# Row statistics of eight norms moved between layers, one power for the rms norm, and another order of the first loads

## The diff under test

The statistics tiles become global (`row_stats`, `row_mean_var`, `row_var_eps`, `row_rstd`). A class `RowStats` takes them in the layer that adds to x last, after the addition, batch by batch or four at a time; GpSimd takes the power of the first 12 batches in that layer too. `layernorm` then does the power of the last four only. Scales of the rms norm are made with one power from the variance; its input is a layer norm, so its mean square is var / (var + eps). `layernorm` has four PSUM banks in place of two and one buffer for all 16 batches. At the start only x and a small group (the identity and the exponents) are waited for; the first norm takes its own statistics, while the queue of loads waits for the others and issues the next.

```diff
+class RowStats:
+
+    KNOWN = 12
+
+    def __init__(self, nc, m, new_semaphore, tag):
+        self.nc, self.m = nc, m
+        self.measured = new_semaphore(f"{tag}_rows_measured")
+        self.combined = new_semaphore(f"{tag}_rows_combined")
+        self.eps_added = new_semaphore(f"{tag}_rows_eps_added")
+
+    def take(self, dve, first, last):
+        m = self.m
+        for b in range(first, last):
+            self.nc.vector.bn_stats(m["row_stats"][:, b, :], m["x"][:, b, :]).then_inc(self.measured, 1)
+        dve.wait_ge(self.measured, last)
+        for b in range(first, last):
+            self.nc.vector.bn_aggr(m["row_mean_var"][:, b, :], m["row_stats"][:, b, :]).then_inc(self.combined, 1)
+
+    def scale(self, pool, first, last, rms=False, step=1):
+        m, h = self.m, slice(first, last)
+        grow, eps = (1.0 + RMS_EPS, RMS_EPS * LN_EPS) if rms else (1.0, LN_EPS)
+        self.nc.gpsimd.tensor_scalar(m["row_var_eps"][:, h], m["row_mean_var"][:, h, 1], grow, eps, ALU.mult, ALU.add) \
+            .then_inc(self.eps_added, 1)
+        pool.wait_ge(self.eps_added, step)
+        return self.nc.gpsimd.tensor_tensor(m["row_rstd"][:, h], m["row_var_eps"][:, h], m["minus_half"][:, h], ALU.pow)
+
+    def scale_known(self, pool, rms=False):
+        pool.wait_ge(self.combined, self.KNOWN)
+        self.scale(pool, 0, self.KNOWN, rms)
+
+
...
+def layernorm(nc, m, tag, known=RowStats.KNOWN, rms_gain=None, keep=None, meanwhile=None):
     with cleared_semaphores(nc) as new_semaphore, ExitStack() as ctx:
+        xn = keep
+            xn = ctx.enter_context(nc.sbuf_tensor(f"{tag}_xn", [P, B, D], F32))
+        flipped = [ctx.enter_context(nc.psum_tensor(f"{tag}_flipped{i}", [P, 4, S], F32)) for i in range(NCH)]
+        row_stats = RowStats(nc, m, new_semaphore, tag)
+        rstd_made, xn_made, xn_flipped, xnT_stored = sem("rstd_made"), sem("xn_made"), sem("xn_flipped"), sem("xnT_stored")
         block = ctx.enter_context(nc.Block())
+        late = [(known, B)] if known else [(0, 8), (8, B)]
+        @block.sync
+        def _(sp):
+            if meanwhile is not None:
+                meanwhile(sp)
         @block.vector
         def _(dve):
+            if not known:
+                for i in range(NCH):
+                    row_stats.take(dve, 4 * i, 4 * i + 4)
+            for b in range(B):
+                if b >= known and b in (known, 8):
+                    dve.wait_ge(rstd_made, 1 + [first for first, _ in late].index(b))
+                nc.vector.tensor_scalar(xn[:, b, :], x[:, b, :], m["row_mean_var"][:, b, 0:1], m["row_rstd"][:, b:b + 1],
+                                        ALU.subtract, ALU.mult).then_inc(xn_made, 1)
         @block.gpsimd
         def _(pool):
+            for n, (first, last) in enumerate(late):
+                if not known:
+                    pool.wait_ge(row_stats.combined, last)
+                row_stats.scale(pool, first, last, rms=rms_gain is not None, step=n + 1).then_inc(rstd_made, 1)
         @block.tensor
         def _(pe):
+            for b in range(B):
+                pe.wait_ge(xn_made, b + 1)
+                nc.tensor.transpose(flipped[b // 4][:, b % 4, :], xn[:, b, :], identity[:, :]).then_inc(xn_flipped, 1)
         @block.scalar
         def _(act):
+            for i in range(NCH):
+                act.wait_ge(xn_flipped, 4 * i + 4)
+                out = xnT[:, 4 * i:4 * i + 4, :]
+                if rms_gain is None:
+                    ins = nc.scalar.copy(out, flipped[i][:, :, :])
+                else:
+                    ins = nc.scalar.activation(out, flipped[i][:, :, :], ACT.Copy, scale=rms_gain[:, 0:1])
+                ins.then_inc(xnT_stored, 1)
+def cross_attention(nc, m, w, tag, meanwhile, masked_keys=False, causal=False, first=None):
+    if first is None:
+        layernorm(nc, m, tag + "_ln")
+    else:
+        layernorm(nc, m, tag + "_ln", known=0, meanwhile=first)
...
 # cross_attention (l0, l3), VectorE, end of each iteration
                 if exists(b - 4):
                     add(b - 4)
+                if exists(b - 5):
+                    dve.wait_ge(added, b - 4)
+                    row_stats.take(dve, b - 5, b - 4)
 # and at the end of GpSimd's queue, in every layer but the last
+            row_stats.scale_known(pool)
...
 # tempered_attention (l1), end of each iteration
+                if exists(c - 4):
+                    dve.wait_ge(added, c - 3)
+                    row_stats.take(dve, c - 4, c - 3)
...
 # refine_experts (l0f), top1_experts (l1f), two_attentions (l2), product_keys (l2f):
 # after the addition to x of a group of four
+                work.wait_freed(dve, name, 0)
+                row_stats.take(dve, 4 * c, 4 * c + 4)
...
-                load(sp, "x", "common", "l0", "ctxT", *[n for n in m if n in dram and n not in ALONE])
-                wait(sp, "x", "common")
-                wait(sp, "l0", "ctxT", *[n for n in m if n in dram and n not in ALONE])
-                load(sp, "l0f", "l1", "l2", "l3f")
+                load(sp, "x", "first", *others)
+                wait(sp, "x", "first")
+
+        def rest(sp):
+            wait(sp, *others)
+            load(sp, "l0f", "l1", "l2", "l3f")
...
-            ("l0_xattn", cross_attention, "l0", dict(masked_keys=True), lambda sp: wait(sp, "l0f")),
+            ("l0_xattn", cross_attention, "l0", dict(masked_keys=True, first=rest), lambda sp: wait(sp, "l0f")),
```

More of the change, by code:

```diff
@@ L104, in end @@
         assert self.n == self.per_pass, (self.n, self.per_pass)
-def layernorm(nc, m, tag, rms_gain=None, keep=None):
+class RowStats:
[22 more added lines that the diff above has]
+        self.scale(pool, 0, self.KNOWN, rms)
@@ L113, in layernorm @@
+def layernorm(nc, m, tag, known=RowStats.KNOWN, rms_gain=None, keep=None, meanwhile=None):
     x, xnT, identity = m["x"], m["xnT"], m["identity"]
     with cleared_semaphores(nc) as new_semaphore, ExitStack() as ctx:
-        def sb(name, shape):
-            return ctx.enter_context(nc.sbuf_tensor(f"{tag}_{name}", shape, F32))
         def sem(name):
             return new_semaphore(f"{tag}_{name}")
-        stats = sb("stats", [P, B, 6])
-        mean_var = sb("mean_var", [P, B, 2])
-        var_eps, square = sb("var_eps", [P, B]), sb("square", [P, B])
@@ L124, in layernorm @@
-        rstd = sb("rstd", [P, B])
+        xn = keep
         if keep is None:
[L126 to L133, removed]
@@ L134, in layernorm @@
-        xn_made = [sem(f"xn_made{k}") for k in range(2)]
-        xn_flipped = [sem(f"xn_flipped{k}") for k in range(2)]
-        xnT_stored = [sem(f"xnT_stored{k}") for k in range(2)]
-        block = ctx.enter_context(nc.Block())
+            xn = ctx.enter_context(nc.sbuf_tensor(f"{tag}_xn", [P, B, D], F32))
+        flipped = [ctx.enter_context(nc.psum_tensor(f"{tag}_flipped{i}", [P, 4, S], F32)) for i in range(NCH)]
+        row_stats = RowStats(nc, m, new_semaphore, tag)
+        rstd_made, xn_made, xn_flipped, xnT_stored = sem("rstd_made"), sem("xn_made"), sem("xn_flipped"), sem("xnT_stored")
@@ L139, in _ @@
+        block = ctx.enter_context(nc.Block())
+        late = [(known, B)] if known else [(0, 8), (8, B)]
[3 more added lines that the diff above has]
+                meanwhile(sp)
         @block.vector
         def _(dve):
[L141 to L155, removed]
+            if not known:
+                for i in range(NCH):
+                    row_stats.take(dve, 4 * i, 4 * i + 4)
@@ L157, in _ @@
+            for b in range(B):
[3 more added lines that the diff above has]
+                                        ALU.subtract, ALU.mult).then_inc(xn_made, 1)
         @block.gpsimd
         def _(pool):
-            own = Chain(pool, pool_step, 0)
-            TT = nc.gpsimd.tensor_tensor
@@ L186, in _ @@
         @block.scalar
         def _(act):
[L188 to L196, removed]
@@ L199, in cross_attention @@
-def cross_attention(nc, m, w, tag, meanwhile, masked_keys=False, causal=False):
-    layernorm(nc, m, tag + "_ln")
+            for i in range(NCH):
[6 more added lines that the diff above has]
+                ins.then_inc(xnT_stored, 1)
@@ L1020, in _ @@
                 temper(i)
-            for c in range(B + 3):
+            for c in range(B + 4):
                 if exists(c - 1):
@@ L1603, in top1_experts @@
         gathered = [sem(f"gathered{i}") for i in range(NCH)]
-        dve_step = sem("dve_step")
+        dve_step, added = sem("dve_step"), sem("added")
+        row_stats = RowStats(nc, m, new_semaphore, tag)
         block = ctx.enter_context(nc.Block())
@@ L1766, in _ @@
                 for b in range(4 * i, 4 * i + 4):
-                    V.scalar_tensor_tensor(x[:, b, :], rows[:, b, :], weight[:, b:b + 1], x[:, b, :], ALU.mult, ALU.add)
+                    V.scalar_tensor_tensor(x[:, b, :], rows[:, b, :], weight[:, b:b + 1], x[:, b, :], ALU.mult, ALU.add) \
+                        .then_inc(added, 1)
+                dve.wait_ge(added, 4 * i + 4)
```

(41 more changed lines are left out.)

## The computation

```python
x = x + _L0_xattn_ref(_layernorm(x), ctx_1024, mask_BxS2_bk0, ...)   # masked cross attention
x = x + _L0_ffn_ref(_layernorm(x), ...)      # experts, iterated
x = x + _L1_xattn_ref(_layernorm(x), ...)    # attention with a learned temperature
x = x + _L1_ffn_ref(_layernorm(x), ...)      # top-1 of 14 experts
x = x + _L2_xattn_ref(_layernorm(x), ...)    # two attentions and a small ffn
x = x + _L2_ffn_ref(_layernorm(x), ...)      # product keys
x = x + _L3_xattn_ref(_layernorm(x), ...)    # causal attention
x = x + _L3_ffn_ref(_layernorm(x), ...)      # gated LoRA

# inside _L2_ffn_ref
def _rmsnorm(x, w, eps=1e-06):
    inv = jax.lax.rsqrt(jnp.mean(x * x, axis=-1, keepdims=True) + eps)
    return x * inv * w
```

## Baseline

| | |
|---|---|
| time, median of 3 runs (lowest to highest) | 1294.65 us (1293.15 to 1295.78) |
| the profiled execution's own time | 1300.77 us |
| its span | 1299.1 us |
| granted TensorE clock, mean | 0.859 |
| TensorE matmul busy | 981.3 us (76%) |
| VectorE busy | 746.6 us (57%) |
| ScalarE busy | 565.4 us (44%) |
| GpSimd busy | 335.5 us (26%) |

### Profiler output for the unedited kernel

How to read it: one execution, slowest core, us unless ns; L and a number is a source line. 1 busy time by engine, 2 the same in 40 slices (tenths; PEclk the granted TensorE clock), 3 DMA queues, 4 the chain that set the end, 5 groups by cost and what they waited for, 6 DMA issues and landing times. The chain is left out here.

```text
span 1299.1 us, 26809 instructions
## 1 busy us (share of the span) xinstructions
PE 981.3 (76%) x10797; PEld 639.1 (49%) x10825; DVE 746.6 (57%) x2078; ACT 565.4 (44%) x914; POOL 335.5 (26%) x364
## 2 busy tenths in 40 slices
PE   2899698998999968986960908854656865689966
PEld 1477433443334326774850906633535644446656
DVE  2476657545556555534552332484999999336652
ACT  2365265544554435533620504671555444145430
POOL 2330200000000015762015552462332332213330
PEclk9799689999999979996975858995779877689987
DMA  6000000000000000004201311000000000000000
GB/s 248 1 2 2 18 1 0 1 1 0 1 0 1 1 1 2 3 3 190 74 2 47 94 43 65 2 1 1 2 2 3 3 1 3 1 2 2 3 1 33
DMA packets 14569, 27.77 MB, mean 21 GB/s; under 512 B 1008, under 2 KB 12272, under 8 KB 13552
## 3 DMA queue, kind: packets, MB, share of 16 engines
q1 hardware_dynamic: 13424, 23.97, 5.1%
q0 software_dynamic: 1024, 2.10, 0.6%
HBM read 20.17 MB, written 5.90 MB: 20 GB/s over the span
## 5 line engine op out<-in xcount | busy, mean ns | idle before, releaser
L1171 PE MATMUL l0f_ctl<-l1f_in,l0f_in 128*128 128x512 f32 x320 | 147.9, 606 | 0.5
L456 DVE TENSOR_REDUCE l_neg_max<-l_scores 128x8 f32<-128x1024 f32 x64 | 78.4, 1225 | 96.2 <-PE l_scores L318 96.2
L2341 ACT COPY l2f_blocks_sb<-l2f_right_t_sb 32x1024 f32<-32x1024 f32 x64 | 66.8, 1043 | 92.8 <-DVE l2f_right_t_sb L2457 91.7
L419 ACT ACTIVATE l_probs<-l_scores 128x1024 f32<-128x1024 f32 x64 | 65.6, 1024 | 81.6 <-PE l_scores L324 81.6
L1171 PEld LDWEIGHTS l0f_ctl<-l1f_in,l0f_in 128*128 128x128 f32 x320 | 62.5, 195 | 73.0 <-issue 71.7
L318 PE MATMUL l_scores<-l_k_heads,l_q_all 32*128 32x256 f32 x512 | 78.8, 427 | 8.3 <-POOL l_k_heads L266 3.8
L164 POOL TENSOR_SCALAR l_ln_var_eps<-l_ln_mean_var 128x8 f32<-128x8 f32 x8 | 2.1, 256 | 311.7 <-DVE l_ln_mean_var L146 311.7
L324 PE MATMUL l_scores<-l_q_all,l_k_heads 32*128 32x128 f32 x1024 | 75.8, 287 | 1.5 <-ACT l_probs L419 1.5
L572 POOL TENSOR_TENSOR l_sim_squares<-l_sim_exps 128x1024 f32<-128x1024 f32 x32 | 60.6, 1895 | 27.3 <-ACT l_sim_exps L686 27.3
L2251 PE MATMUL l2f_sim_ps<-l1f_in,xnT 128*128 128x512 f32 x32 | 28.9, 1008 | 47.9 <-DVE l1f_in L2425 47.2
L318 PEld LDWEIGHTS l_scores<-l_k_heads,l_q_all 32*128 32x128 f32 x512 | 49.0, 199 | 32.8 <-issue 31.1
(11 more groups left out here) (425 smaller groups left out, 2446.1 us busy)
## 6 DMA issues: line engine op xcount, KB each, us to landing
l1f_in<-in_l1f SPq DMA_DIRECT2D x1, 4580.0 KB, 14.7
l0f_in<-in_l0f SPq DMA_DIRECT2D x1, 2302.5 KB, 8.9
l1f_in<-in_l2u SPq DMA_DIRECT2D x1, 2048.0 KB, 7.9
sorted_rows<-common_in SPq DMA_DIRECT2D x1, 1856.0 KB, 10.6
l0f_in<-in_l2f SPq DMA_DIRECT2D x1, 1792.5 KB, 19.4
l1f_sorted<-sorted_rows SPq DMA_DIRECT2D x7, 256.0 KB, 4.6
expert_rows<-l1f_y SPq DMA_DIRECT2D x7, 256.0 KB, 2.3
x_in<-in_x SPq DMA_DIRECT2D x1, 1024.0 KB, 4.9
```

The lines of the kernel that those rows point to most:

```text
L419: nc.scalar.activation(probs[c % 2][:, 2 * pair:2 * pair + 2], scores2[:, :, :, :, :], ACT.Exp, scale=SCORE_SCALE).then_inc(exp_done, 1)
L456: V.tensor_reduce(out, scores1[:, :, :, :, :].rearrange("p g j t s -> p (g j) t s"), AX.X, ALU.max, negate=True).then_inc(max_taken, 1)
L1171: return nc.tensor.matmul(out, lhs, rhs, start=start, stop=stop)
L2341: A.copy(blocks[rows, :, u, :], right_t[rows, :, :]).then_inc(blocks_made, 1)
```

## Measured

Change in run time: -2.2%.

The kernel after takes 1266.64 us (median of 4 runs, 1265.62 to 1268.33) against 1295.22 us (4 runs, 1293.15 to 1296.31) for the kernel before beside it: ratio 0.9783, 95% interval 0.9765 to 0.98, 28.6 us less. The profiled execution after took 1266.0 us, near its median. The one of before took 1300.77 us, 5.6 us above its median, so the two spans differ by 34.9 us, more than the medians do; from the traces I take gaps between layers, which repeat to 0.1 us, and not the difference of the spans.

A forecast was written before the change was run, and what follows sets the result against it. No engine is saturated around the change; a serial chain between layers bounds it. Gains of 44 us less 17 us added give 27 us, or 1267.5 us, with 1259 to 1277 at 8 chances in 10.

The forecast's parts named there:

- Six layer norms: Gaps between layers: 12 batches known on entry remove 4.44 us from first statistic to first normalised batch, 26.6 us saved.
- the last statistics left on the path: Ends of layers: 1.3 us in four layers and two times 0.5 in three stay on the path, 8 us cost.
- The rms norm: Gap and scale of the rms norm: saves 4.4 us and two idle times, 2.83 and 2.74, 10 us.
- The start: Kernel start: statistics from about 7 us, by fours, put the projections at about 18.5 instead of 26.15, saving 7.6 us.
- The cost inside the layers: Statistics moved into the layers before: 8 us on the path, about 4 in the product keys, 5 elsewhere, 17 us.
- The product keys' term: Product keys, about 910 to 1105 us, VectorE 90% busy: three groups of four batches cost about 4 us.
- the 5 us: Layers other than the product keys: an allowance of 5 us for the moved statistics.
- TensorE's clock: Stage starts: shorter gaps may keep TensorE's clock higher; nothing was counted for it.
- The way to the slower side: VectorE's in-order queue puts every moved statistic on the path, 45 us, giving 1296 us; slower by over 0.2% had 0.02.

## Review

### Why the prediction was right, and where its terms were off

The main cause of the gain is that the serial chain of statistics and power no longer stands between the layers. When the norms took all statistics themselves again and the layers took them too, the kernel needed 31.9 us more (ratio 1.0029 of the kernel before, where the change has 0.9783). Moving them was not free: 16.3 us of that came back as their cost inside the layers (ratio 0.9903 with the statistics in the norms alone), so that the move itself is worth 15.6 us (0.0120 of 1297.4 us; the intervals leave 4 to 5 us of doubt on each of these). The early start, 8.7 us in the trace of a kernel with the old start, and the single power, 3.6 us in the trace of one with the old powers, make up most of the rest of the 28.6 us. The times of those two kernels, 6.4 and 1.4 us above the changed one, have about 6 us of doubt each and agree with that, but don't fix it.

- Six layer norms were to save 4.44 us each, 26.6 us, with the last statistics left on the path. Right in mechanism. Six gaps, from the last addition to x to the first normalised batch, went from 35.6 to 16.9 us, 18.7 less. The saving of 4.44 us each is there; what was left behind the last addition is 0.8 us where batches come singly and 1.3 us where they come by fours, 7.7 us over seven layers where 8 were predicted.
- The rms norm was to save 10 us. Gap and normalisation of that layer went from 17.07 to 7.85 us, 9.2 less with 1.3 us of late statistics already taken off, so 10.5. Its larger part is the knowledge of 12 batches: with the two old powers put back in the new arrangement the trace shows only 3.6 us more.
- The start was to save 7.6 us. This term was too small: the projections moved from 26.15 to 17.15 us, 9.0. The first statistic was put at about 7 us and came at 6.34; and the norm was put at 11.5 us up to the projections, for its statistics by fours, and took 10.8, as long as the old one (15.40 to 26.15). The chain by fours is 0.26 us longer than by eights, and the two banks more take 0.19 us off the transposes. When all loads were waited for again the first normalised batch came at 19.77 in place of 11.05 us, and the layer behind it was no shorter for it (113.52 and 113.54 us, at the same granted clock).
- The cost inside the layers, 17 us with the late statistics, came out at 16.3. Of it 4 us were put in the product keys and 5 in other layers. The product keys paid 3.8 us (220.7 us without the statistics, 224.5 with them, at the same granted clock, 0.79, with VectorE 89% busy), the others perhaps 3.6 (16.3 in all by the runs, less 8.9 behind the last additions and 3.8), a remainder no larger than the uncertainty of the 16.3. The last attention pays nothing: without and with the statistics its body (the layer between its norm and its last addition to x) took 126.6 us in traces where TensorE's granted clock was 0.94, and 123.7 us where it was 0.97. The layer with two attentions may pay 1 to 4 us: 97.7 to 99.0 us in four traces with the statistics, 94.8 and 96.7 us in the two without. Where the others pay stays open. The product keys' term had a working, and it held; the 5 us were an allowance without one, and that the 3.6 us come near it, with 1.1 us of a barrier that was not foreseen (the next point), is luck.
- Not foreseen: in the layer of the top-1 experts the barrier comes 2.27 us after VectorE's last statistic, where other layers show 0.9 to 1.14. GpSimd's power on 12 batches had ended 3.6 us before the norm began, as the timeline after shows:

```profile
750.15 2.31 POOL L131 TENSOR_TENSOR row_rstd<-row_var_eps,first_in 128x12 f32<-128x12 f32 x1
...
753.44 0.38 DVE L123 BATCH_NORM_AGGREGATE row_mean_var<-row_stats 128x2 f32<-128x6 f32 x4
756.08 0.20 POOL L128 TENSOR_SCALAR row_var_eps<-row_mean_var 128x4 f32<-128x4 f32 x1 [3.63 <-SPq L141]
756.09 4.20 DVE L167 TENSOR_SCALAR l_rows_sb<-x_in,row_mean_var,row_rstd 128x128 f32<-128x128 f32 x16 [2.27 <-PEq L43]
```

The gathers are the indirect loads that GpSimd issues in that layer ahead of the power. With the statistics in the norm alone, and so no power behind the gathers, 6.98 us passed there from the start of the last additions to the first normalised batch: 1.14 for the additions, 4.71 for the chain and 1.13 for the barrier. So 1.1 us there come with the moved work. That it is the power behind the gathers was not tried by itself.
- TensorE's clock, for which nothing was counted. Shorter gaps did not keep it up. Ahead of the transposes of the second norm TensorE idled 6.1 us before and 2.5 us after, and both times the norm ran at a granted clock of 0.50, which is 1.2 GHz; so did the other six norms behind a gap, but one that had 0.56 before. The second norm's stretches before and after (length, busy us of each engine, granted clock):

```profile
core 0: us, PE busy (x) PEld busy (x) DVE busy (x) ACT busy (x) POOL busy (x), PEclk, DMA share, GB/s
145.90:150.90 5.00, 4.45 (x16) 2.92 (x16) 4.33 (x19) 1.77 (x4) 1.94 (x3) 0.50 0.00 0
```

```profile
131.30:136.10 4.80, 4.32 (x16) 2.91 (x16) 4.19 (x16) 1.76 (x3) 1.23 (x2) 0.50 0.01 3
```

- The way to the slower side, every moved statistic on the path: it did not happen. Only the product keys have VectorE close to full; in the attentions the single batches' statistics fall into times in which VectorE waits for TensorE. In the last one VectorE was busy 65.9 us with them and 60.4 without, and the body took 123.7 us both times; the first one's body was no longer with them either (113.5 us after at a granted clock of 0.94, 115.6 before at 0.93).

### What to carry to other kernels

A reduction that opens a stage can be taken in the stage before, piece by piece as each piece becomes final; what stays between the stages is only the last piece, and here it was 0.8 to 1.3 us of 4.4. Price it on the engine that takes it: here it cost its full time in the product keys, where that engine was 89% busy, and nothing that could be measured in the last attention, where it was busy half of the time and waits for another. Doing the work in both places, and in the old place alone, gives gain and cost apart, in two runs.

### What was not expected of the hardware

A power on GpSimd took 1.03 us on 4 columns (one for each batch), 1.64 to 1.71 us on 8 and 2.27 to 2.31 on 12, with 2.71 in the layer of the iterated experts. Each four columns more took about 0.65 us, which leaves about 0.4 us that does not grow with them (an estimate from these times). So one power over 12 batches ahead of the gap and one over four inside it cost GpSimd no more than the two over eight did (3.3 us each way), while the one in the gap ends within the 3.2 us of the first twelve normalisations.
